# Four of the first batch's side items change places: context turn, second key projection, mask turns

## The edit

In the first batch's list, `ctx` goes ahead of `v2` in step 4, `k1` goes from the end of step 6 to the start of step 7, and `s-mask0` and `s-mask1` go ahead of `v1` and `v3` in steps 11 and 12. The other lists and all functions stay as they are.

```diff
-        STEP_FIRST = {0: ["y2", "y3"], 1: ["s-v0", "s-xw"], 2: ["s-v1"], 3: ["v0"], 4: ["v2", "ctx"], 5: ["y4", "s-rows"],
-                      6: ["y5", "k0", "k1"], 7: ["s-o0"], 8: ["cv", "s-o1"], 9: ["y6", "s-x0"], 10: ["y7", "s-x1"],
-                      11: ["v1", "s-mask0"], 12: ["v3", "s-mask1"], 13: STEP_ITEMS[13], 14: STEP_ITEMS[14]}
+        STEP_FIRST = {0: ["y2", "y3"], 1: ["s-v0", "s-xw"], 2: ["s-v1"], 3: ["v0"], 4: ["ctx", "v2"], 5: ["y4", "s-rows"],
+                      6: ["y5", "k0"], 7: ["k1", "s-o0"], 8: ["cv", "s-o1"], 9: ["y6", "s-x0"], 10: ["y7", "s-x1"],
+                      11: ["s-mask0", "v1"], 12: ["s-mask1", "v3"], 13: STEP_ITEMS[13], 14: STEP_ITEMS[14]}
```

## The program it belongs to

```python
x = _layernorm(x + _L0_attn_ref(x, Q, K, V, O))
# q, k, v = einsum('nhm,btm->bnth', Q | K | V, x); attn = softmax(where(causal, q k^T, -1e10))
# einsum('ma,bqa->bqm', O, attn v)
x = _layernorm(x + _L0_xattn_ref(x, ctx_1024, ctx_1024, Wq, bq, ..., mask))
# K = proj(k, Wk, bk); scores = _rope(Q) _rope(K)^T; masked softmax; p V; out @ Wo.T + bo
x = _layernorm(x + _L0_ffn_ref(x, norm_weight, gate_w, w1, b1, w2, b2))   # top 2 of 8 experts
```

## Where the time went without the edit

| | us |
|---|---|
| median of 3 runs (lowest to highest) | 297.95 (296.58 to 299.21) |
| the profiled execution's own time | 298.86 |
| its span in the profile | 297.1 |
| TensorE (PE) busy in it | 272.0 (92%) |
| VectorE (DVE) busy | 173.4 (58%) |
| ScalarE (ACT) busy | 163.4 (55%) |
| GpSimd (POOL) busy | 90.8 (31%) |

### Profiler output for the unedited kernel

One profiled execution on the slowest core, in us unless ns is written; L12 is line 12 of the kernel. 1 busy time (PEld: TensorE's weight loads), 2 busy tenths in 40 slices (PEclk: granted clock), 3 DMA queues, 4 the chain that ended last, 5 costly groups with the idle time before them and its releaser, 6 DMA issues.

```text
span 297.1 us, 6478 instructions
## 1 busy us (share of the span) xinstructions
PE 272.0 (92%) x2210; PEld 201.4 (68%) x2210; DVE 173.4 (58%) x739; ACT 163.4 (55%) x460; POOL 90.8 (31%) x200
## 2 busy tenths in 40 slices
PE   7998989999999999999999988888998899999990
PEld 3665858687786868769677875565664487777790
DVE  1576645466594765846768576475564753333365
ACT  1277766957768777776883034535658524444400
POOL 1033523535444463543642031005434100000012
PEclk9999999999999999999999999999999999999997
DMA  7920110001003010031100301830000000000002
GB/s 212 334 43 11 31 24 0 11 17 42 0 29 88 21 35 3 29 80 28 28 2 28 85 1 61 229 109 6 1 2 1 0 2 0 3 0 0 2 6 76
DMA packets 23376, 12.48 MB, mean 42 GB/s; under 512 B 7362, under 2 KB 23077, under 8 KB 23333
## 3 DMA queue, kind: packets, MB, share of 16 engines
q1 hardware_dynamic: 21810, 11.25, 14.1%
q10 hardware_dynamic: 1526, 0.74, 0.9%
HBM read 10.18 MB, written 1.70 MB: 40 GB/s over the span
## 4 chain that ended last, share of the span: by engine, by line
PE 72%; DVE 12%; DMA 5%; issue 4%; ACT 3%; POOL 2%; SPq 1%; DVEq 0%; POOLq 0%; ACTq 0%
PE pd L1276 8%; PE ps L711 8%; PE pd L826 5%; PE ps L718 5%; PE px L838 4%; PE ps L238 4%; PE ps L1241 4%; PE pd L824 3%; PE px L1241 3%; PE px L857 3%; PE px L861 2%; PE px L859 2%; DVE early L931 2%; PE pd L838 2%; DVE nmaxx L300 2%
## 5 line engine op out<-in xcount | busy, mean ns | idle before, releaser
L552 POOL TENSOR_TENSOR prob<-prob,rinv 128x128 f32<-128x128 f32 x64 | 25.9, 404 | 90.6 <-DVE rinv L949 90.4
L554 POOL TENSOR_TENSOR prob<-prob,rinv 128x256 f32<-128x256 f32 x64 | 39.4, 616 | 0.0
L942 DVE CUSTOM_DVE_ANT_0 prob<-pd,causal 128x128 f32<-128x128 f32 x64 | 18.2, 285 | 34.5 <-issue 15.5
L711 PE MATMUL ps<-early,big 128*128 128x256 f32 x128 | 32.9, 394 | 1.8 <-ACT big L601 1.2
L610 ACT ACTIVATE prob<-prob,nmax 128x256 f32<-128x256 f32 x64 | 31.9, 498 | 0.0
L617 ACT ACTIVATE prob_T<-px 128x384 f32<-128x384 f32 x32 | 15.7, 489 | 26.6 <-PE px L838 26.5
L1629 ACT ACTIVATE early<-pd 128x1024 f32<-128x1024 f32 x16 | 16.4, 1024 | 22.3 <-PE pd L1717 22.3
L1386 DVE SCALAR_TENSOR_TENSOR k_op<-pd,comb,k_op 128x128 f32<-128x128 f32 x48 | 13.5, 344 | 25.9 <-PE pd L1276 25.9
L1276 PEld LDWEIGHTS pd<-k_op 128*128 128x128 f32 x224 | 26.3, 192 | 3.4 <-issue 3.3
L711 PEld LDWEIGHTS ps<-early,big 128*128 128x128 f32 x128 | 23.2, 195 | 7.6 <-ACT big L601 1.6
L944 DVE CUSTOM_DVE_ANT_0 prob<-pd,causal 128x256 f32<-128x256 f32 x64 | 26.8, 419 | 0.0
(11 more groups left out here) (236 smaller groups left out, 600.4 us busy)
## 6 DMA issues: line engine op xcount, KB each, us to landing
q_op<-q_parts_d SPq DMA_DIRECT2D x12, 192.0 KB
big<-in_L_ffn_w SPq DMA_DIRECT2D x4, 512.0 KB, 6.0
k_op<-k_parts_d SPq DMA_DIRECT2D x36, 32.0 KB
q_parts_d<-q_parts SPq DMA_DIRECT2D x4, 192.0 KB, 1.9
z_T<-in_L_attn_K ACTq DMA_DIRECT2D x2, 256.0 KB, 5.4
z_T<-in_L_attn_Q SPq DMA_DIRECT2D x2, 256.0 KB, 5.3
big<-in_L_attn_V SPq DMA_DIRECT2D x1, 512.0 KB, 7.6
rope<-const_rope SPq DMA_DIRECT2D x1, 512.0 KB, 6.4
```

Source lines behind the costliest of these rows:

```text
L552: nc.gpsimd.tensor_tensor(prob[:, s, 0:P], prob[:, s, 0:P], rinv[:, s, 0:1].broadcast_to((P, P)), ALU.mult)
L554: nc.gpsimd.tensor_tensor(prob[:, s, P:3 * P], prob[:, s, P:3 * P], rinv[:, s, 1:2].broadcast_to((P, S)), ALU.mult).then_inc(prob_ready, 1)
L711: last = nc.tensor.matmul(bank[:, i * S:(i + 1) * S], qk_T[:, 8 * i + j, :], x_T[:, bass.ds(b * S, S)], start=True, stop=True)
```

## Timing with the edit

The kernel needs nearly the same time, 0.45% less.

The changed kernel takes 296.06 us (median of 20 runs, 295.31 to 298.11), the kernel before 297.15 us (median of 20 runs, 296.58 to 299.31). The ratio is 0.9955, with a 95% interval of 0.9937 to 0.9973: 1.3 us less, between 0.8 and 1.9 us. The two medians lie 1.1 us apart.

The account below looks back on a forecast made before the run. TensorE was taken to set the pace in the first batch; 0.3 + 0.5 + 0.4 = 1.2 us, of which some 1.0 us was to reach the end, giving 296.9 us, 0.35% under the median before, between 295.4 and 298.5 us.

Parts of the forecast that it names:

- y4 starts about 0.3 us earlier: Step 4, first batch: y4 waits for the context's 0.27 us copy, not the 0.58 us value copy; about 0.3 us won.
- k1's wait of 0.56 us: Second key projection, first batch: head 4's turn fills TensorE's wait for y5's copy; 0.5 us won.
- the next batch's first y product wins about 0.4 us: End of first batch: that product waits for VectorE's last mask copy, not v3's copy; about 0.4 us won.
- the earlier inversion of head 6's sums: VectorE inverts them ahead of k1's chain of splits, ending GpSimd's 3.38 us wait; counted as nothing.
- k1's chain of splits: Strongest way to slower: one step later, it delays masking heads 8 and 9 and the context's value product; 299.0 us.
- most of 1.2 us reaches the end: The three gains lie on TensorE's own line, so some 1.0 us of their sum was expected at the kernel's end.

## Looking back

### Why the prediction was right, and where its terms were off

The main cause of the measured gain: TensorE, which sets the pace in the first batch, lost three waits, one of them whole and two in part, for PSUM banks that other engines still had to empty: 0.64 us ahead of y4 became 0.32, 0.56 us ahead of k1 became 0.23, and 0.52 us ahead of the next batch's first y product went. Three kernels with one part of the change each shortened the first batch by 0.31 us (context turn), 0.31 us (second key projection) and 0.51 us (mask turns), 1.13 us in all. With all three it was 1.17 us shorter, 30.20 against 31.37 us from the first score product to the next batch's first y product. The parts add up to within 0.04 us: in each of the three kernels the two waits that it did not touch stayed as they were, and no later one grew to take back what was won.

- That y4 starts about 0.3 us earlier, because it waits for the context's copy and not for the longer value copy: right. Its wait went from 0.64 to 0.32 us.
- That k1's wait of 0.56 us goes nearly whole, 0.5 us, because head 4's turn fills it: this is the step that failed, by size. In the kernel before, the turn holds TensorE for 0.33 us before the next product follows, so 0.23 us of the wait remained, and 0.31 to 0.33 us were won. What fills a gap gains its own length, not the gap's; the prediction sized the gap and not the filler.
- That the next batch's first y product wins about 0.4 us: the mechanism was right, the size somewhat low. The wait of 0.52 us went whole, and the product now starts before the turn ahead of it has ended: 0.64 us. The first mask turn's move gave 0.13 us of this back, so the two mask moves alone won 0.51 us. The prediction did not price that move; it puts the mask turn in place of v1 behind a wait for y7's copy, 0.23 us before and 0.24 us after, that the prediction left out. With that one move undone in the changed kernel the batch took 30.09 us in place of 30.20.
- That the earlier inversion of head 6's sums is worth nothing, since GpSimd feeds a turn two steps on: right, though the wait of 3.38 us did not end as the prediction has it. It fell to 1.20 us ahead of head 6 and rose from 1.03 to 2.88 us ahead of head 7. With k1's chain put back ahead of it on VectorE, GpSimd waited 3.38 us again and the batch took 30.21 us, the same as without.
- That k1's chain of splits might hold up the masking of heads 8 and 9, or the context's value product: it did not. In the changed kernel the chain's last operation starts at 28.18 us and takes 0.29 us, and VectorE then stands idle for 0.76 us until the scores of head 8 come; the context's value product starts without a wait:

```profile
28.18 0.29 DVE L1002 TENSOR_TENSOR k_parts<-rot,k_parts 128x128 bf16<-128x128 f32 x1
29.24 0.29 DVE L942 CUSTOM_DVE_ANT_0 prob<-pd,causal 128x128 f32<-128x128 f32 x1 [0.76 <-PE pd L826]
```

- That most of 1.2 us reaches the end, some 1.0 us: no loss shows. TensorE keeps the 1.17 us to its last products, and the measured 1.3 us (0.8 to 1.9) holds 1.0 and 1.17 alike, so it cannot tell them apart. That the sum of 1.2 us came so near is luck in part: one term was too large, one too small, and the errors nearly cancelled.
- That the time would be 296.9 us, against a measured 296.06: most of the 0.8 us between them lies in the starting point, 297.95 us from three runs where 20 runs gave 297.15. The range of 295.4 to 298.5 us held no gain at all as well, so the terms are tested by the traces and not by the time.

The Trainium skill, "Perfetto Trace Analysis", section "Matmuls" under "Optimizing Tensor Performance", says that independent groups of matmuls should go round through different banks, so that the emptying of one overlaps the next group's products. The traces here agree as far as they go: where the bank two places back was empty in time, TensorE went on without a gap (the next batch's first y product after the change), and where it was not, it waited (0.64 us ahead of y4 before it). With two banks in turn the order counts too: the same products on the same two banks took 1.17 us less once the engine that had to empty a bank was done sooner, or other work stood in between.

### What to carry to other kernels

Where an engine is busy nearly throughout, list its few waits by name and ask for each which other piece of its own work can stand there; price the gain by the smaller of the wait and the piece. Where items share banks in turn, look at what has to empty the bank two places back: a short copy ahead of a long one, or a copy on the engine that is idle just then, is worth the difference. A long wait in the table of an engine off the path, such as 3.38 us on GpSimd, may be worth nothing: ask when its product is used.

### What the runs showed of the hardware

The time that the same work takes on TensorE is repeatable to hundredths of a microsecond once it runs, but its start is not. From the first score product to the first batch's y4 it is 10.85 us in all four kernels that turn the context early, while that product itself started between 11.15 and 13.24 us in the seven traces. This start, not the change, makes the larger part of the difference between the profiled executions (295.36 to 299.04 us). In the chain of waits, the kernel before and the one with k1 moved alone, which begin with the same instructions, read in this stretch:

```profile
5.75 1.97 PE pd L674 x8
7.72 1.28 PE px L679 x3
8.99 2.43 PE ps L711 x8
```

```profile
5.71 1.09 PE pd L674 x8
6.81 0.65 PE px L679 x3
7.45 0.13 issue
7.58 1.96 PE ps L711 x8
```

The load that the eight turns (L674) wait for had come equally early, but they took 1.97 against 1.09 us, the three warm-up products (L679, 512 columns each) 1.28 against 0.65 us and the eight y products 2.43 against 1.96 us. One product of 512 columns took 0.43 us in the one and 0.22 us in the other: 1.2 and 2.4 GHz. The Trainium skill, "TensorE: Matmul & The Clock Gate", Part 1, section "Wait — 56ns, not 53.3ns?", gives 426.7 ns for such a product while TensorE is cold and 215.7 ns once it is warm, and the rows agree.

The traces also hold the granted clock itself, and it tells the two apart: the record of the full clock (2.4 GHz) begins at 10.3 us in the kernel before and at 5.4 us in the one with k1 moved alone. The clock row by microseconds shows 1.00 in this stretch in both, but ahead of that record there is none, so those figures measure nothing. In the two traces whose first score product came at 13.2 us the record begins at 10.3 and 10.5 us, in the five others at 4.8 to 6.9 us. In the one at 6.9 us, the whole change with k1's chain put back ahead of head 6's inversion, the clock rose in the midst of the eight turns, and they took 1.85 us. Why it rose late in two launches is not shown. TensorE's work until then does not tell: with the context's turn moved alone (10.5 us) and with k1 moved alone (5.4 us) it ran the same warm-up products and then stood 0.61 and 0.66 us waiting for the load ahead of the eight turns.
